# Pairs of groups written out without loop and barrier, the next pair's first slot inside the closing of the experts

### What does this kernel compute?

```python
x = layernorm(x + rwkv4(x))            # 4 layers, each a time mix and a channel mix
x = layernorm(x + cross_attn(x, ctx))  # 16 heads of 8, with a bias per key
x = layernorm(x + moe(x))              # 2 rounds: 2 shared units, 6 experts, top 2, RMS norm

def time_mix(x, l):                    # layer l
    h = layernorm(x) * ln1_w[l] + ln1_b[l];  hh = shift_by_one_token(h)
    k, v, r = (mix(h, hh, tm) @ W.T for tm, W in ((tmk, Wk), (tmv, Wv), (tmr, Wr)))
    return x + (sigmoid(r) * wkv(k, v)) @ Wo.T   # wkv: a running softmax over the tokens
```

### What was edited?

The loop over pairs becomes a Python loop inside one block, so that each engine's program holds the four pairs one after the other; no barrier stands between pairs, semaphores count on (`past(name, p)` is what p pairs add to one), and waits that guard buffers and PSUM banks are added. Slots of pairs 1 to 3 begin at k = 1: their slot 0 is issued by the pair before, in the second round of the experts and behind it. The last pair loads and normalises nothing ahead.

```diff
-        with nc.Fori(0, PAIRS) as pair:
-            with nc.Block() as block:
+        with nc.Block() as block:
...
+                for p in range(PAIRS):
...
-        def slots():
-            for k in range(2 * LAYERS + 1):
+        def slots(p):
+            for k in range(1 if p else 0, 2 * LAYERS + 1):
...
# TensorE, in the last round of the experts and behind it
                             if u < UNITS - 1:
                                 gate(u + 1)
+                            if (j, u) == (ROUNDS - 1, UNITS - 2) and p < PAIRS - 1:
+                                turned_rows(p + 1, 0, 0)
...
                         if j < ROUNDS - 1:
                             keep_turning(1, 1, 16)
+                    if p < PAIRS - 1:
+                        key(p + 1, 0, 0)
+                        value(p + 1, 0, 0)
+                        receptance(p + 1, 0, 0)
+                        keep_turning(0, 0, 80)
+                        time_mixed(p + 1, 0, 0)
...
+                    def receptance(p, s, l):
+                        if p and l == 0:
+                            pe.wait_ge(sig["var"][s], past("var", p) - 1)
+                        shifted_product(s, l, 1, WR, 3).then_inc(sig["r_ready"][s], 1)
...
# ScalarE, behind the experts
+                    if p < PAIRS - 1:
+                        normed_h(p + 1, 0, 0, 1)
+                        key_and_receptance(p + 1, 0, 0)
+                        decays(p + 1, 0, 0)
+                        inverse_of(p + 1, 0, 0)
...
# VectorE, in the experts and in the closing
-                            if u > SHARED:
+                            if u > SHARED and p < PAIRS - 1:
...
+                                elif (j, step) == (1, 1):
+                                    dve.wait_ge(sig["next_rstd"][s], past("next_rstd", p + 1))
+                                    first_normed(s)
...
                             variances(s, x, RMS_EPS, rms=True)
+                        if j == ROUNDS - 1 and p < PAIRS - 1:
+                            arguments(p + 1, 0, 0)
...
                         variances(s, x, EPS)
-                    for s in both:
-                        normed(s, xn, x).then_inc(sig["xn"][s], 2)
-            nc.all_engine_barrier(sems_to_clear=range(used[0].num, used[-1].num + 1))
+                    if p < PAIRS - 1:
+                        n_cv = numerators(p + 1, 0, 0)
+                    for s in both:
+                        normed(s, xn, x).then_inc(sig["xn"][s], 1)
+                    if p < PAIRS - 1:
+                        gated(p + 1, 0, 0, n_cv)
+                        dve.wait_ge(sig["xn"][0], past("xn", p + 1))
+                        rows_added(p + 1, 0, 0)
+        nc.all_engine_barrier(sems_to_clear=range(used[0].num, used[-1].num + 1))
```

More of the change, by code:

```diff
@@ L69, with past @@
     "z_part", "z_done",
-    "next_var", "next_rstd",
+    "next_var", "next_rstd", "first_xn",
 ]
+ADDED = dict(
+    {name: 16 for name in ("x_loaded", "ctx_loaded", "stored")}, bias_loaded=32,
+    **{name: 2 * LAYERS + 2 + ROUNDS for name in ("var", "rstd")}, xn=2 * LAYERS + 2,
+    **{name: 2 * LAYERS + 1 + ROUNDS for name in ("xT", "h")},
+    **{name: LAYERS for name in ("r_ready", "k_ready", "v_ready", "sr", "kp", "den", "inv", "act_own", "rwkv", "wo",
+                                 "mixed2", "cr", "sig", "cv")},
+    **{name: 3 * LAYERS for name in ("args", "decays")},
+    **{name: FF * LAYERS for name in ("kf", "relu", "squared")},
+    **{name: 1 for name in ("qT", "kT", "vT", "q_kept", "k_kept", "v_kept", "bias_split", "inverse", "divided", "attn",
+                            "first_xn")},
+    **{name: ROWS for name in ("s_ready", "s_max", "mT", "mT_out", "st_ready", "probs", "pv", "heads_out")},
+    **{name: ROUNDS for name in ("x_new", "gate", "gate_max", "gate_exp", "w_split", "wT", "wT_out", "z_done")},
+    **{name: ROUNDS * UNITS for name in ("up", "h_out", "g_ready", "silu", "t_out", "z_part")},
+    wb=ROUNDS * EXPERTS, next_var=2, next_rstd=2)
+def past(name, p):
+    return ADDED[name] * p
 def network(nc, xs, ctxT, biasT, bias_rows, wl, wx, we, wrout, vec, rows, bdown, const, dup, out):
@@ L173, in network @@
         xa = xn
+        first_xn = [inner(t) for t in sa]
         xT = mr
@@ L202, in load_x @@
         def load_x(sp, s, first):
-            sp.dma_start(x0[s][:, :, :], xs[bass.ds(first, ROWS), :, :].rearrange("b t c -> t b c")).then_inc(
+            sp.dma_start(x0[s][:, :, :], xs[first:first + ROWS, :, :].rearrange("b t c -> t b c")).then_inc(
                 sig["x_loaded"][s], 16)
@@ L336, in network, with _ @@
         nc.all_engine_barrier(sems_to_clear=range(used[0].num, used[-1].num + 1))
-        with nc.Fori(0, PAIRS) as pair:
-            with nc.Block() as block:
-                both = range(STREAMS)
-                @block.sync
-                def _(sp):
-                    for s in both:
-                        first = pair * (STREAMS * ROWS) + s * ROWS
-                        sp.dma_start(ctxs[s][:, :], ctxT[:, bass.ds(first * P, N)]).then_inc(
+        with nc.Block() as block:
+            both = range(STREAMS)
+            @block.sync
+            def _(sp):
+                for p in range(PAIRS):
+                    for s in both:
+                        first = ROWS * (STREAMS * p + s)
+                        if p:
+                            sp.wait_ge(sig["vT"][s], past("vT", p))
+                            sp.wait_ge(sig["probs"][s], past("probs", p))
+                        sp.dma_start(ctxs[s][:, :], ctxT[:, first * P:first * P + N]).then_inc(
@@ L348, in _ @@
                             sig["ctx_loaded"][s], 16)
-                        sp.dma_start(kbias[s][:, :], biasT[:, bass.ds(first, ROWS)]).then_inc(
+                        sp.dma_start(kbias[s][:, :], biasT[:, first:first + ROWS]).then_inc(
                             sig["bias_loaded"][s], 16)
                     for s in both:
-                        first = pair * (STREAMS * ROWS) + s * ROWS
-                        sp.wait_ge(sig["cv"][s], LAYERS)
-                        sp.dma_start(brow[s][:, :], bias_rows[:, bass.ds(first * P, N)]).then_inc(
+                        first = ROWS * (STREAMS * p + s)
@@ L356, in _ @@
+                        sp.wait_ge(sig["cv"][s], past("cv", p + 1))
+                        sp.dma_start(brow[s][:, :], bias_rows[:, first * P:first * P + N]).then_inc(
                             sig["bias_loaded"][s], 16)
+                    if p < PAIRS - 1:
+                        for s in both:
+                            sp.wait_ge(sig["var"][s], past("var", p) + 2 * LAYERS)
+                            load_x(sp, s, ROWS * (STREAMS * (p + 1) + s))
                     for s in both:
-                        sp.wait_ge(sig["var"][s], 2 * LAYERS)
@@ L370, in _ @@
-                @block.gpsimd
-                def _(pool):
+                        first = ROWS * (STREAMS * p + s)
+                        sp.wait_ge(sig["xn"][s], past("xn", p + 1))
+                        sp.dma_start(out[first:first + ROWS, :, :].rearrange("b t c -> t b c"), xn[s][:, :, :]
+                                     ).then_inc(sig["stored"][s], 16)
+                for s in both:
+                    sp.wait_ge(sig["stored"][s], past("stored", PAIRS))
+            @block.gpsimd
@@ L374, in _ @@
+            def _(pool):
+                for p in range(PAIRS):
                     norms = 2 * LAYERS + 1 + ROUNDS + 1
                     order = []
-                    for time_mix, channel_mix in slots():
+                    for time_mix, channel_mix in slots(0):
                         order += [part[0] for part in (time_mix, channel_mix) if part]
@@ L390, in _ @@
                             root(s)
-                        if n < 2:
+                        if n < 2 and p < PAIRS - 1:
                             for s in both:
-                                ahead_root(pool, s, n + 1)
-                @block.tensor
-                def _(pe):
+                                ahead_root(pool, s, past("next_var", p) + n + 1)
+            @block.tensor
+            def _(pe):
+                for p in range(PAIRS):
                     def transposes(s, src, bank):
@@ L421, in keep_turning, with turned_rows, key, value @@
                             nc.tensor.matmul(ps[s][:, bank, 0:P], IDENT, IDENT, start=True, stop=True)
+                    def turned_rows(p, s, l):
+                        if l:
+                            pe.wait_ge(sig["xn"][s], past("xn", p) + 2 * l)
+                        else:
+                            pe.wait_ge(sig["first_xn"][s], past("first_xn", p) + 1)
+                            if p:
+                                pe.wait_ge(sig["h_out"][s], past("h_out", p))
+                        transposes(s, xn if l else first_xn, 0).then_inc(sig["xT"][s], 1)
+                    def key(p, s, l):
+                        pe.wait_ge(sig["h"][s], past("h", p) + 2 * l + 1)
```

(151 more changed lines are left out.)

199 lines of the change are left out of this document (75 added, 124 removed).

### Where does the old version spend its time?

How to read it: one execution, slowest core, us unless ns; L and a number is a source line. 1 busy time by engine, 2 the same in 40 slices (tenths; PEclk the granted TensorE clock), 3 DMA queues, 4 the chain that set the end, 5 groups by cost and what they waited for, 6 DMA issues and landing times. The chain is left out here.

```text
span 1685.6 us, 26401 instructions
## 1 busy us (share of the span) xinstructions
PE 1417.4 (84%) x10640; PEld 1000.9 (59%) x10640; DVE 1068.1 (63%) x2861; ACT 774.2 (46%) x1170; POOL 133.6 (8%) x140
## 2 busy tenths in 40 slices
PE   0999988899499997799949998879876999978985
PEld 0766666565367775655536666565544776656553
DVE  4777754565577784467467777445665777554665
ACT  3466543535255554354426554435423556443542
POOL 2000000010100000000010000000010000000001
PEclk9999989999799998999979999899997999989998
DMA  4000000000000000000010000000001000000000
GB/s 160 1 1 1 1 26 2 1 1 1 27 1 1 1 7 20 2 1 1 1 27 1 1 1 7 20 2 1 1 1 27 1 1 1 9 18 2 1 1 13
DMA packets 14760, 16.48 MB, mean 10 GB/s; under 512 B 2190, under 2 KB 11804, under 8 KB 14492
## 3 DMA queue, kind: packets, MB, share of 16 engines
q1 hardware_dynamic: 13564, 9.35, 2.0%
q10 hardware_dynamic: 1056, 5.24, 0.8%
HBM read 12.49 MB, written 2.10 MB: 9 GB/s over the span
## 5 line engine op out<-in xcount | busy, mean ns | idle before, releaser
L421 PE MATMUL ps<-CONST 128*128 128x128 f32 x2128 | 253.1, 277 | 0.0
L421 PEld LDWEIGHTS ps<-CONST 128*128 128x128 f32 x2128 | 248.4, 194 | 2.4 <-issue 1.9
L382 POOL TENSOR_TENSOR rstd<-veps,HALF 128x4 f32<-128x4 f32 x96 | 99.1, 1032 | 1233.1 <-DVE veps L820 1070.1
L400 PE MATMUL ps<-CONST,xn 128*128 128x128 f32 x320 | 53.1, 292 | 140.9 <-DVE xn L855 102.3
L652 ACT ACTIVATE hp<-ps,VECS 128x512 f32<-128x512 f32 x64 | 49.3, 777 | 252.6 <-PE ps L400 252.6
L938 DVE TENSOR_REDUCE smax<-ps 128x16 f32<-128x2048 f32 x32 | 73.3, 2292 | 91.5 <-PE ps L510 91.5
L410 PE MATMUL ps<-mk,W 128*128 128x512 f32 x256 | 122.3, 623 | 9.5 <-DVE mk L843 9.5
L400 PEld LDWEIGHTS ps<-CONST,xn 128*128 128x128 f32 x320 | 35.0, 144 | 155.7 <-DVE xn L855 102.9
L405 PE MATMUL ps<-W,kf 128*128 128x128 f32 x1024 | 124.1, 275 | 0.0
L410 PE MATMUL ps<-mr,WE 128*128 128x512 f32 x256 | 121.2, 596 | 0.0
L405 PEld LDWEIGHTS ps<-W,kf 128*128 128x128 f32 x1024 | 119.2, 192 | 0.0
(11 more groups left out here) (168 smaller groups left out, 2555.5 us busy)
## 6 DMA issues: line engine op xcount, KB each, us to landing
W<-wl ACTq DMA_DIRECT2D x4, 832.0 KB, 5.7
x<-xs SPq DMA_DIRECT2D x10, 256.0 KB, 4.0
ctxs<-ctxT SPq DMA_DIRECT2D x8, 256.0 KB, 3.3
kf<-bias_rows SPq DMA_DIRECT2D x8, 256.0 KB, 2.9
out<-xn SPq DMA_DIRECT2D x8, 256.0 KB, 2.3
WE<-we ACTq DMA_DIRECT2D x1, 1536.0 KB, 9.0
ROWB<-rows SPq DMA_DIRECT2D x1, 268.0 KB, 5.5
kf<-wx ACTq DMA_DIRECT2D x1, 192.0 KB, 7.6
```

Of the source, the lines that this page charges most:

```text
L382: nc.gpsimd.tensor_tensor(rstd[s][:, :], veps[s][:, :], HALF[:, :], ALU.pow).then_inc(sig["rstd"][s], 1)
L400: last = nc.tensor.transpose(ps[s][:, bank, b * P:(b + 1) * P], src[s][:, b, :], IDENT)
L421: nc.tensor.matmul(ps[s][:, bank, 0:P], IDENT, IDENT, start=True, stop=True)
```

### How long did it take before?

| | before |
|---|---|
| median of 3 runs | 1689.77 us (1688.66 to 1695.17) |
| the profiled execution's own time | 1687.24 us |
| its span in the trace | 1685.6 us |
| TensorE (PE) busy | 1417.4 us, 84% of the span |
| VectorE (DVE) busy | 1068.1 us, 63% |
| ScalarE (ACT) busy | 774.2 us, 46% |
| GpSimd (POOL) busy | 133.6 us, 8% |
| mean granted TensorE clock | 0.958 of full speed |

### Faster or slower?

Run time went down by 2.5%.

The changed kernel takes 1647.68 us (median of 4 runs, 1640.35 to 1654.18) where the kernel before takes 1689.22 us (4 runs, 1685.53 to 1695.17). The ratio is 0.9748, 95% interval 0.97 to 0.9796: 41.5 us less. The profiled execution took 1654.18 us, the slowest of the four; its span is 1652.4 us against 1685.6 us.

The account below looks back on a forecast made before the run. TensorE was taken to pace the experts, a serial chain the seams. 14 us a seam less about 1 us gives 13 us, three times 39 us, plus 2 us for the look-ahead: 41 us less, 1648 us, likely 1639 to 1660.

Parts of the forecast that it names:

- Its mechanism: At the seam between pairs: barrier gone, first rows normalised and turned within the experts, what remains mostly VectorE work.
- its largest term: Seam, last expert product to second slot's transposes: 43.8 us before, 14 us less at each seam.
- The VectorE chain of the new seam: Closing 12.7 us plus first slot's own VectorE work, some 9.7 us; output projection's operand ready near 452, from 429.6.
- TensorE is the later of the two: In the seam: key, value, receptance about 5 us, filler 18.3 us; TensorE free near 453, costing about 1 us.
- The added work in the experts: Normalisation and transposes added in the full TensorE of the experts: about 1 us less gain a seam.
- The last pair's dropped look-ahead: Last pair: dropping work for rows nobody uses, where VectorE has room, gains 2 us.
- The strongest case against the change: Seam still 43.8 us, instructions holding each other up; experts' added work 3 us each time: 1699 us; slower 0.02.

### Why was the prediction right?

The forecast was 1648 us, 41 us less, and 41.5 us less was measured. Its mechanism and its largest term are shown; its closeness in the total is partly luck, for three terms were off by 1 to 3 us in all with different signs, and the clock, which was no term, moves the total by more.

**The main cause is the seam between two pairs.** In the old kernel 43.8 us passed from the last expert product to the transposes of the next pair's second slot; in the new one 28.9 us, where the forecast had 29.8 us. Measured between two power operations of GpSimd, one behind a variance at either end of the seam, where all seams can be read alike, each of the three became 14.9 to 15.1 us shorter, 44.8 us in all. With the pairs written out but the first slot left behind the closing, the distance was 36.05 us and the kernel took 1669.9 us against 1691.6 us before: about half of the gain is the removal of the wait for the store, the barrier and the jump (7.7 us at the first seam, 22.6 us at the three), the rest is the overlap (7.2 us and 22.2 us). The old trace splits the first part no further than this: the next pair's first load was issued at 446.81, 4.6 us after the last normalisation ended (442.23), and VectorE began 2.9 us behind that:

```profile
446.81 0.37 SPq L347 DMA_DIRECT2D ctxs<-ctxT  x1
```

How much of it is the store's landing, how much the barrier and how much the jump stays open. The Trainium skill's page "Advanced Engine Details and Errata", section Control Flow Timing, gives an always-taken branch as about 51 ns; by that figure the jump is, as an estimate, under a hundredth of the 7.7 us, but no run here had the jump alone.

**The VectorE chain of the new seam was sized well.** The forecast added the closing and the first slot's own VectorE work and put the operand of the output projection 22.4 us behind the last expert product (452 against 429.6); it came 21.7 us behind (453.70 - 431.96). The overlap wins because in the old first slot VectorE waited for others, 6.25 us before its scan alone; now TensorE and ScalarE make the scan's operand while VectorE does the closing.

**TensorE is the later of the two, as forecast.** The 80 filler products (matmuls of the identity, 160 records, with no use for the result) were to be done about 1 us behind VectorE. They were done 1.5 us behind (455.17 against 453.70), and the chain of the new seam is TensorE throughout. With 68 products instead of 80 the seam lost 1.2 us, at all three seams: the filler, not VectorE, ends it. It does not pay for its length either: with none, TensorE idled 16.44 us and its granted clock fell to 0.52, and the seam was the same within 0.3 us, the time 1648.41 us.

**The added work in the experts costs less than the 1 us forecast.** The normalisation and the transposes that moved into the second expert round lengthen it from 61.28 us to 61.71 us where the clock is full, 0.4 us a pair; with the pairs written out and this work left behind the closing it took 61.26 to 61.29 us.

**The last pair's dropped look-ahead was the mis-sized term.** It is the loading and normalising of rows that nobody uses. 2 us were forecast and 0.65 us measured: the second round takes 61.26 us with it and 61.27 us without, the first 61.69 us before the change and 61.04 us after it. TensorE paces these rounds (busy for 46.22 of 48.00 us in a stretch of the old trace), and most of VectorE's extra work lies beside it.

**What the sum left out is TensorE's clock elsewhere.** Three seams of 14.9 us, less 3 x 0.4 us in the experts, and 0.65 us in the last pair are 44.2 us, where the forecast added up to 41 us; the medians lie 41.5 us apart, and the interval of their ratio, 0.97 to 0.9796, is 34 to 51 us and holds both. The profiled execution gained only 33.2 us (its span is 1652.4 us, before 1685.6 us). Its attention took 291.1 us instead of 280.4 us, over four pairs, at a lower granted clock (0.88 against 0.93 in the first pair), and two of its second expert rounds took 1.6 us more than at full clock; 3.1 us less at the start made up for a part. In that first pair, ahead of any seam, the attention took 70.0 us in the old kernel's trace, 73.5 us in the new one's, and 72.6, 72.6, 69.6 and 71.5 us in the four variants made for this study, with the same instructions. So there the filler of the seams can't be its cause, and the spread of the new kernel's runs (1640.35 to 1654.18 us) is of the size of what four pairs can so gain or lose. Whether something in the new kernel makes the low clock more frequent is open. In the one trace of the old kernel all four attentions have a clock of 0.93; of the 20 in the five traces of the pairs written out, seven have 0.93 or 0.95 and twelve 0.87 or 0.88. But that old execution (1687.24 us, clock 0.958 over the whole of it) was one of the faster: seven further runs of the old kernel took 1682.94 to 1693.85 us, with a clock of 0.959 in the fastest and 0.947 in the slowest, so its clock varies too.

The strongest case against the change, that the first slot's instructions hold up the closing in program order, did not come: VectorE shows no wait from 431.1 to 453.7 us (busy for 21.87 of 22.60 us), and the stores leave 17.4 us behind the last expert product instead of 11.6 us, with nothing waiting for them.

### What carries over to other kernels?

Where a loop's turn ends in a serial chain and begins with another, count the chain on the engine that does most of it with its waits left out: that sum, with the time of whatever else must stand in the same queue, was good to 1 us for the overlapped seam. Writing the turns out and interleaving two chains are separate gains (7.7 us and 7.2 us here), and the first can be had without the second. A filler that keeps TensorE busy should end before the operand is ready: here the last 12 of 80 products cost 1.2 us at each seam, and having no filler cost about as much as having too long a one.

### What was unexpected of the hardware?

An idle TensorE cost little. In the variant without the filler it was idle for 16.44 us at a seam, and the granted clock fell to 0.52; behind that the output projection took 2.07 us instead of 1.06 us and the 44 records after it 5.66 us instead of 5.08 us, and the stretch from 464 to 477 us was at 1.00 again. Had those 44 records doubled like the projection, they would have taken some 10 us, as an estimate.

The same instructions of the first pair's attention took between 69.6 and 73.5 us in six traces. The second expert round of the new kernel's first pair took 63.3 us and that of the second pair 61.7 us: in the first 12 us the granted clock was 0.86 against 1.00, and four records of a transpose took 1.12 us against 0.66 us, as at the lower of the two levels (1.2 GHz) against the higher (2.4 GHz). The Trainium skill's page "TensorE: Matmul & The Clock Gate", Part 1, says that the number of slow matmuls at a kernel's start differs from run to run of one kernel; no run here shows the start so closely, but these traces show the like in the middle of a kernel, worth some 1.6 us in an expert round and up to 4 us in an attention.
